# Values projected once a token and laid out by transfers, in a six-layer local-attention kernel

## The edit

The values of a chunk are projected once a token, in 3 tiles of 128, 128 and 64 tokens and two halves of columns: 6 steps a chunk, into a new tile `vnat` with tokens in their own order. SyncE's queue then copies `vnat` into the overlapping blocks of `vals`: the even blocks between the swap and the spread of the chunk's units 2 and 6, the odd blocks behind the spread, and the 32 tokens before a layer's second chunk behind the swaps of its units 0 and 4. A layer's first chunk has zeros before it, which are set once. TensorE waits for these transfers before it takes the values of a chunk's units 0 and 4. The loads of the output weights move to the end of a layer's first chunk, those of the feed-forward weights to units 2 and 6 of the second.

```diff
+VT = -(-CH // P)
+VW = [min(P, CH - t * P) for t in range(VT)]
...
+        vnat = sb("vnat", [P, VT, NP * P])
...
-        V_STEPS = [(b, h) for h in range(2) for b in range(NB)]
-        V_SLOTS = (2, 2, 1, 2, 2, 0, 1, 0)
+        V_STEPS = [(t, h) for h in range(2) for t in range(VT)]
+        V_SLOTS = (2, 1, 0, 1, 1, 1, 0, 0)
         NV = len(V_STEPS)
+        HEADS_OF = [slice(h * NP * P // 2, (h + 1) * NP * P // 2) for h in range(2)]
...
+            def vals_free(f, h):
+
+                if f:
+                    sp.wait_ge(valued, NP * (f - 1) + NP // 2 * (h + 1))
+
+            def lay_halo(f, h):
+
+                vals_free(f, h)
+                sp.dma_start(vals[0:WIN, 0, HEADS_OF[h]], vnat[VW[-1] - WIN:VW[-1], VT - 1, HEADS_OF[h]]).then_inc(halo_in[h], 16)
+
+            def lay_even(f, h):
+
+                sp.wait_ge(v_taken, NV * f + NV // 2 * (h + 1))
+                vals_free(f, h)
+                cols = HEADS_OF[h]
+                sp.dma_start(vals[WIN:KB, 0:NB:2, cols], vnat[0:QB, :, cols]).then_inc(vals_in[h], 16)
+                sp.dma_start(vals[0:WIN, 2:NB:2, cols], vnat[P - WIN:P, 0:VT - 1, cols]).then_inc(vals_in[h], 16)
+
+            def lay_odd(f, h):
+
+                cols = HEADS_OF[h]
+                sp.dma_start(vals[0:KB, 1:NB:2, cols], vnat[P - KB:P, 0:VT - 1, cols]).then_inc(vals_in[h], 16)
+
             for s in range(NU):
+                f, at = s // NP, s % NP
                 swap(s)
+                if f % C and at in (0, NP // 2):
+                    lay_halo(f, at // (NP // 2))
+                if at in (2, 6):
+                    lay_even(f, at // (NP // 2))
                 spread(s)
-                l, at = s // (C * NP) + 1, s % (C * NP) - NP
-                if l < L and at >= 0:
-
-                    if at == 0 and l >= 2:
+                if at in (2, 6):
+                    lay_odd(f, at // (NP // 2))
+                l = f // C + 1
+                if l < L and f % C == 0 and at >= NP - LOADS:
+
+                    if l >= 2:
+                        sp.wait_ge(wo_done, C * NP * (l - 1))
+                    load_out(l, at - (NP - LOADS))
+                if l < L and f % C and at in (2, 6):
+                    if l >= 2:
                         sp.wait_ge(f_down, C * (l - 1))
-                    if at < LOADS:
-                        load_out(l, at)
-                    elif at == LOADS:
-                        load_ffn(l)
+                    load_ffn(l, at // (NP // 2))
...
+            nc.gpsimd.memset(vals[0:WIN, 0, :], 0.0)
...
             def take_values(n, bank):
...
-                nc.scalar.activation(vals[:, b, h * half:(h + 1) * half], bank[0:KB, :], ACT.Copy).then_inc(v_taken, 1)
+                if f:
+                    act.wait_ge(vals_in[h], 48 * f)
+                if f % C and t == VT - 1:
+                    act.wait_ge(halo_in[h], 16 * (f // C + 1))
+                nc.scalar.activation(vnat[0:VW[t], t, HEADS_OF[h]], bank[0:VW[t], :], ACT.Copy).then_inc(v_taken, 1)
...
             def values(u):
                 f = u // NP
                 if u % NP in (0, NP // 2):
-                    pe.wait_ge(v_taken, NV * f + (NV // 2 if u % NP == 0 else NV))
+                    h = u % NP // (NP // 2)
+                    pe.wait_ge(vals_in[h], 48 * (f + 1))
+                    if f % C:
+                        pe.wait_ge(halo_in[h], 16 * (f // C + 1))
...
             def project_values(n, bank):
-                f, (b, h) = n // NV, V_STEPS[n % NV]
+                f, (t, h) = n // NV, V_STEPS[n % NV]
...
-                    last = nc.tensor.matmul(bank[0:KB, :], xs[xn][:, f % 2, b * QB:b * QB + KB], wv[wn][:, h * SPLIT:(h + 1) * SPLIT],
+                    last = nc.tensor.matmul(bank[0:VW[t], :], xs[xn][:, f % 2, WIN + t * P:WIN + t * P + VW[t]], wv[wn][:, h * SPLIT:(h + 1) * SPLIT],
                                             start=(i == 0), stop=(i == len(PRODUCTS) - 1))
```

More of the change, by code:

```diff
@@ L573, in branch_b @@
         v_filled, v_taken = sem("v_filled"), sem("v_taken")
+        vals_in, halo_in = ([sem(f"{what}_in{h}") for h in range(2)] for what in ("vals", "halo"))
         xa_ready, xb_ready = sem("xa_ready"), sem("xb_ready")
@@ L640, in load_raw, with load_ffn @@
                 sp.dma_start(weight_parts(k)[0], raw_source(k, w_qk, w_v)).then_inc(raw_w_in[k % RING], 16)
-            def load_ffn(l):
-                sp.dma_start(w1[:, l % 2, :], w_1[l]).then_inc(ffw_in, 16)
-                sp.dma_start(w2[:, l % 2, :, :], w_2[l].rearrange("(j p) d -> p j d", p=P)).then_inc(ffw_in, 16)
+            def load_ffn(l, i):
+                if i == 0:
+                    sp.dma_start(w1[:, l % 2, :], w_1[l]).then_inc(ffw_in, 16)
+                else:
+                    sp.dma_start(w2[:, l % 2, :, :], w_2[l].rearrange("(j p) d -> p j d", p=P)).then_inc(ffw_in, 16)
             for k in splits_of(-1, RING):
@@ L932, in take_values @@
             def take_values(n, bank):
-                u, (b, h) = n // NV * NP, V_STEPS[n % NV]
-                half = NP * P // 2
+                f, (t, h) = n // NV, V_STEPS[n % NV]
                 act.wait_ge(v_filled, n + 1)
-                if u:
-                    act.wait_ge(valued, u - NP // 2 if h == 0 else u)
-                nc.scalar.activation(vals[:, b, h * half:(h + 1) * half], bank[0:KB, :], ACT.Copy).then_inc(v_taken, 1)
+                if f:
[3 more added lines that the diff above has]
+                nc.scalar.activation(vnat[0:VW[t], t, HEADS_OF[h]], bank[0:VW[t], :], ACT.Copy).then_inc(v_taken, 1)
             def square(f):
```

## The program it belongs to

```python
x = attn_layer(shift_tokens(x), Wqkv[i], q_scale[i], k_scale[i], Wo[i]) + x
x = ffn_layer(shift_tokens(x), ...) + x

# attn_layer, 16 heads of 64 numbers, windows of 32 tokens
q, k, v = split(x @ Wqkv)                  # v: one row of 1024 numbers a token
q, k = l2norm(q) * qs, l2norm(k) * ksc     # then rotary tables with a scale
sim  = q @ k.T * 8                         # a window's queries on its own and the previous window
attn = softmax(where(mask, -max, sim))
out  = (attn @ v) @ Wo
```

## Baseline

| | before |
|---|---|
| time, median of 3 runs | 997.19 us (986.78 to 997.8) |
| the profiled execution | 998.11 us, span of its slowest core 996.6 us |
| spans of the eight cores | 979.5 to 996.6 us |
| TensorE matmul busy | 837.5 us (84%), 7,548 matmuls |
| VectorE, ScalarE, GpSimd busy | 70%, 64%, 38% |
| chain that ended last | TensorE 47% of the span, issue 7%, ScalarE 6%, VectorE 5%, DMA 2% |
| SyncE's DMA queue | 69,528 packets, 87.65 MB, 31.5% of 16 engines' span |

### Its profile

One profiled execution on the slowest core, in us unless ns is written; L12 is line 12 of the kernel. 1 busy time (PEld: TensorE's weight loads), 2 busy tenths in 40 slices (PEclk: granted clock), 3 DMA queues, 4 the chain that ended last, 5 costly groups with the idle time before them and its releaser, 6 DMA issues.

```text
span 996.6 us, 24724 instructions; the slowest of 8 cores (979.5 to 996.6 us)
## 1 busy us (share of the span) xinstructions
PE 837.5 (84%) x7548; PEld 502.5 (50%) x7548; DVE 693.0 (70%) x1001; ACT 637.3 (64%) x1279; POOL 378.0 (38%) x326
## 2 busy tenths in 40 slices
PE   0443788887858899999999999999999999999994
PEld 0300222222225666666666666666666666666662
DVE  7544567673256777877777777777787878878762
ACT  0110454535646688787877787787877778786852
POOL 9100212121225454444553454443644354533430
PEclk9955898989969999999999999999999999999997
DMA  3069000000014444433543344433533344323310
GB/s 87 21 110 179 11 3 1 2 1 2 1 57 116 127 135 133 129 91 110 148 120 115 91 129 133 134 92 107 158 118 106 96 129 133 106 84 93 106 55 13
DMA packets 69654, 89.22 MB, mean 90 GB/s; under 512 B 11272, under 2 KB 52888, under 8 KB 69272
## 3 DMA queue, kind: packets, MB, share of 16 engines
q1 hardware_dynamic: 69528, 87.65, 31.5%
HBM read 23.06 MB, written 1.63 MB: 25 GB/s over the span
## 4 chain that ended last, share of the span: by engine, by line
PE 47%; issue 7%; ACT 6%; DVE 5%; DMA 2%; POOL 2%; SPq 1%; DVEq 0%; ACTq 0%; POOLq 0%
PE pqk L1016 7%; PE pscore L1039 7%; PE pqk L1092 5%; PE pout L1074 5%; PE pqk L1024 5%; PE pturn L1092 4%; PE pturn L1058 4%; PE py L1084 3%; PE pscore L1033 2%; DMA rinv<-rinvc 2%; POOL prob L707 2%; SPq L664 1%; DVE xa L818 1%; ACT sq L896 1%; PE px L1107 1%
## 5 line engine op out<-in xcount | busy, mean ns | idle before, releaser
L707 POOL TENSOR_TENSOR prob<-prob,rec 128x480 f32<-128x480 f32 x96 | 115.3, 1201 | 314.1 <-DVE rec L787 314.1
L374 ACT ACTIVATE a_work<-a_pS 128x640 f32<-128x640 f32 x128 | 88.3, 703 | 131.5 <-PE a_pS L430 129.9
L703 POOL TENSOR_TENSOR rot<-rot,swp 128x640 f32<-128x640 f32 x96 | 150.2, 1564 | 56.5 <-DVE swp L760 56.5
L760 DVE TENSOR_TENSOR rot<-raw,table 128x640 f32<-128x640 f32 x96 | 93.7, 976 | 67.0 <-ACT raw L897 66.7
L760 DVE TENSOR_TENSOR swp<-swp,table 128x640 f32<-128x640 f32 x96 | 102.5, 1068 | 34.3 <-DMA swp<-raw 34.2
L315 DVE TENSOR_REDUCE a_halfmax<-a_pG 128x1 f32<-128x512 f32 x120 | 79.2, 689 | 53.3 <-PE a_pG L407 52.0
L264 POOL TENSOR_TENSOR a_diag<-a_work,a_misc 128x128 f32<-128x128 f32 x80 | 36.5, 456 | 199.0 <-ACT a_work L374 195.4
L892 ACT ACTIVATE raw<-pqk,scales 128x320 f32<-128x320 f32 x96 | 50.5, 526 | 85.8 <-PE pqk L1016 85.4
L1039 PE MATMUL pscore<-qkn 64*64 64x96 f32 x1920 | 100.1, 248 | 0.0
L1039 PEld LDWEIGHTS pscore<-qkn 64*64 64x64 f32 x1920 | 82.0, 133 | 22.3 <-issue 22.3
L769 DVE SCALAR_TENSOR_TENSOR qkn<-rinv,rot 128x640 f32<-128x640 f32 x96 | 85.4, 889 | 6.0 <-DMA rinv<-rinvc 5.2
(11 more groups left out here) (153 smaller groups left out, 1753.5 us busy)
## 6 DMA issues: line engine op xcount, KB each, us to landing
swp<-raw SPq DMA_DIRECT2D x192, 160.0 KB, 2.1
rinv<-rinvc SPq DMA_DIRECT2D x384, 80.0 KB, 2.1
raw_w<-in_w_qk SPq DMA_DIRECT2D x24, 256.0 KB, 2.9
raw_w<-in_w_v SPq DMA_DIRECT2D x12, 256.0 KB, 3.7
wo<-in_w_oB SPq DMA_DIRECT2D x24, 128.0 KB, 2.4
w<-in_w SPq DMA_DIRECT2D x6, 384.0 KB, 3.5
table<-in_cB SPq DMA_DIRECT2D x1, 1280.0 KB, 25.1
a_kstack<-part_scr SPq DMA_DIRECT2D x6, 192.0 KB
```

The source lines that it names most:

```text
L374: nc.scalar.activation(prob[:, n % NPROB, :].rearrange("p (c n) -> p c n", c=C), chunks((pS0, pS1)[n % 2]), ACT.Exp, scale=SCALE_A).then_i ...
L703: nc.gpsimd.tensor_tensor(rot[:, u % 2, :, :], rot[:, u % 2, :, :], swp[:, u % 2, :, :], ALU.add).then_inc(rotated, 1)
L707: nc.gpsimd.tensor_tensor(prob[:, u % 2, :, :], prob[:, u % 2, :, :], rec[:, u % 2, :].rearrange("p (b o) -> p b o", o=1).broadcast_to([P, ...
L760: nc.vector.tensor_tensor(dst[:, u % 2, :, :], src[:, u % 2, :, :], table[:, which:4:2, cols], ALU.mult).then_inc(done, 1)
```

## A guess before measuring

From 340 us on, TensorE's order was taken to bound the kernel, with a second loop as each slot's floor. Value steps -11 us, values' wait 0 and swap delay +4 us gave 990 us, range 972 to 1004.

## Timing with the edit

Slower: a run takes 5.6% more time than it did.

The changed kernel takes 1058.28 us (median of 4 runs, 1044.22 to 1065.43) against 991.99 us for the kernel before (985.91 to 997.8). The ratio is 1.0564, 95% interval 1.047 to 1.0659: it is 5.6% slower. Every ratio here is of fast executions alone (1053.25 and 1044.22 us of these four), without those more than 1.5% above the kernel's fastest or with one die at a lower granted clock. The profiled execution took 1053.25 us, with a span of 1051.6 us on its slowest core; the other cores lie between 1029.0 and 1043.3 us, so all cores lost, not one.

A forecast was written before the change was run, and what follows sets the result against it.

The forecast's parts named there:

- the value steps: Head-pair slots: dropping four of ten value steps a chunk gives -0.9 us a chunk, -11 us over twelve.
- the values' wait for the layout: Slot 3: odd blocks land near 647.1, half a microsecond less, against values starting at 645.87; eats the dropped step's gain: 0.
- the delay of the next swap: Transfer queue: the next swap, behind 384 KB, arrives about a microsecond later; +0.3 us a chunk, +4 us.
- The forecast's premise: From 340 us on: TensorE's order sets the end, the chain stays on it nearly throughout; a value step takes 0.87 us.
- The second loop: Within a slot, projection through copies, rotation, normalisation to next score: the one-step slot is at its floor; slot 2 gains 0.1 us.
- The way to the other side: Both halves of every chunk: layout bursts delay swap and values, 31 us against 11 gained, 1017 us; chance of slower 0.10.

## Afterwards

### Why the prediction was wrong

The forecast was 990 us within 972 to 1004, 7 us less than before; the change took 1058.28 us, 5.6% more than before. All three terms of its sum failed: the value steps (forecast -11 us), the values' wait for the layout (nothing) and the delay of the next swap (+4 us). By the median span of the eight cores they came to about +8 us (with the moved loads), +24 us, and +23 us for all that the transfers hold up on their queue: it was 983.8 us before, 991.9 with the layout transfers left out, 1015.0 with them issued and unread, 1039.3 with the whole change. The main cause of the measured outcome is the layout transfers, on the queue that also carries each unit's swap and spread. Without them, with all else of the change in place, the kernel took 1010.13 us (ratio 1.0128); with them issued and read by nothing 1032.69 (1.0341); with the values waiting for them 1058.28 (1.0564). So 2.1% is what the transfers do to the other transfers behind them, 2.2% is TensorE's wait for their landing, and 1.3% is what the rest of the change costs. Part of that 1.3% goes with a core that enters branch B some 14 us late, as some cores of the kernel before do: by the median of the eight cores, which such a core hardly moves, the parts are 2.3, 2.4 and 0.8%, and the weight loads moved alone cost nothing (983.2 us against 983.8).

- *Fewer value steps shorten the slots that lose one; -0.9 us a chunk in sum.* This step failed. The slots named (eight a chunk, one for each head pair) did get shorter, by about the forecast sizes (slot 1 by 0.70 us for 0.8, slot 4 by 0.54 for 0.4, slot 6 by 0.49 for 0.4). But the forecast priced each slot by itself, and the slot behind a shortened one got longer: slot 2 by 0.44, slot 7 by 0.34, and slot 5, put at +0.8 for its added step, by 1.35. With the transfers left out a chunk takes 0.6 us more, not 0.9 less. Dropping four steps without adding one anywhere didn't change that (ratio 1.014, still without the transfers). The forecast's premise, that the chain of waits stays on TensorE nearly throughout, held for the 21 us that were read, but from 400 to 900 us TensorE has 68% of it. The second loop, through ScalarE's copies, the swap, VectorE and the score, was seen in one slot and not taken as a limit on the chunk's sum. With four steps dropped, TensorE's waits for VectorE's normalisation grew from 8.7 to 16.1 us and for ScalarE's squares from 3.2 to 9.0 (400 to 900 us), which speaks for that loop but doesn't prove it; in slot 3 a granted clock of 0.92 in place of 1.00 had a part.
- *The values wait about a microsecond for the odd blocks, which only eats slot 3's gain.* The mechanism was right, the size wrong, and the wait in slot 7 was left out of the sum. The landing was taken at 3.4 us and the issue right behind a spread of 2.35 us; measured were 4.2 us, and a spread that takes 3.87 us to issue behind the even blocks' 512 KB. TensorE waited up to 4.3 us, slot 3 went from 7.24 to 10.36 us and slot 7 from 7.20 to 8.93. The kernel whose values read nothing of the transfers was faster by 1.0564 / 1.0341, 2.2%.
- *The next swap, behind 384 KB, comes a microsecond late and costs 0.3 us a chunk.* The delay was right in kind, its price was not: in one slot the swap behind the odd blocks landed 3.6 us after its issue in place of 2.1. With the transfers issued and unread a chunk took 59.0 us, 2.0 more than without them, and the swap's share of the chain went from 3.9% to 12.0%. The forecast set the bytes against 290 GB/s for a full queue; the queue's share was indeed only 51.2%, and yet each burst stands as a whole ahead of the next swap.
- *The way to the other side: bursts delay swaps and values by 1.3 us in both halves of each chunk, 1017 us.* That is what happened, at about one and a half times that size (47 us in place of 31, by the median core), and without the 11 us that were set against it; it was given one chance in ten.
- A point that was not foreseen: behind the 4 us wait TensorE ran at its lower clock, 1.2 GHz, the score 1.80 us in place of 0.97. The Trainium skill, "TensorE: Matmul & The Clock Gate", "Part 1: The HAM clock gate", lists two states of the clock gate, 1.2 and 2.4 GHz; the trace agrees, 1.80 being near twice 0.97. Filling that wait in one of a chunk's two halves with ten matmuls brought the score, 1.86 us by the timeline, back to 1.04 us and left the time where it was (1054.43 us), so the clock behind that wait explains little of the loss; behind the other half's wait it was not restored.

Moving the transfers ahead of the swap bears the reading out: TensorE's wait for them fell from 25.2 to 0.8 us on one core between 400 and 900 us, and the kernel became slower still, 1092.18 us, since the swap now stood behind them (VectorE's wait for swaps 80.2 us in place of 39.1). The Trainium skill, "DMA: Bandwidth & Descriptors", section "Queues, rings and completion order", says that each DMA engine consumes the descriptors of a ring in order. The trace agrees: a swap behind 896 KB of layout landed after 4.44 us, the median swap before after 2.1.

What stays open: which link of the loop takes back the six steps' gain, the clock's exact part, and how the transfers' cost divides between SyncE's longer issuing and the longer landing. Putting the transfers on another queue was not tried.

### What to carry to other kernels

Before work is moved from an engine to a queue, look at what stands behind it there: a transfer that a loop waits for every slot (here the swap, 2.1 us) can pay for each burst issued ahead of it, though the queue's mean share is only half. And where a second loop is nearly as long as the one that is shortened, as it seems to be here, a shorter slot can come back as a longer next one; price the whole period, not each slot.

### What the runs showed of the hardware

A 384 KB copy from SBUF to SBUF, in rows of 2 KB, landed 4.2 us after its issue (median of 48). A 384 KB weight load took 3.5 us in the kernel before and 4.6 in the changed one, where it is issued right behind the layout. Issuing is not free of the queue's load: a spread transfer that otherwise takes about 0.6 us to issue took 1.24 and 1.33 us when it followed 512 KB of layout. A wait of 4.3 us on TensorE was followed by a granted clock of 0.55 over the next 7 us, in which it took the values, the layer norm's mean, the score and part of the next projection.
